# A dense mixture-of-experts stage on eight NeuronCores: the second product of each expert turned round, its passes summed in PSUM, and the gates worked out earlier

## The chip, the cores and the metric

The kernel runs on the 8 NeuronCores of one Trainium2 chip, 4 on each die. The batch of 32 sequences is split over the cores, 4 to each; the cores run the same program and exchange nothing. The metric is the device time in microseconds (us) of the slowest core, for one launch.

## What is computed

The reference is four transformer blocks in a row on x (32 sequences x 112 tokens x 256 numbers) with a context of 375 tokens for each sequence. The change is in the feed-forward part of the second block, where every token passes through a shared expert and through all of 8 experts, of which two count for it:

```python
def moe_ffn(x, gate_w, exp_w1, exp_w2, sh_w1, sh_w2):
    xf = x.reshape(-1, d)
    sh = jax.nn.silu(jnp.einsum('nd,hd->nh', xf, sh_w1))
    sh = jnp.einsum('nh,dh->nd', sh, sh_w2)
    logits = jnp.einsum('nd,ed->ne', xf, gate_w)
    topk_vals, topk_idx = jax.lax.top_k(logits, K)
    topk_gates = jax.nn.softmax(topk_vals, axis=-1)
    gates = jnp.zeros((n, E)).at[jnp.arange(n)[:, None], topk_idx].set(topk_gates)
    h = jax.nn.silu(jnp.einsum('nd,ehd->neh', xf, exp_w1))
    eo = jnp.einsum('neh,edh->ned', h, exp_w2)
    sel = jnp.einsum('ned,ne->nd', eo, gates)
    return (sh + sel).reshape(b, s, d)
```

Here d = 256, the hidden width is 1024, E = 8 and K = 2. The input is the RMS norm of x, and the result is added to x.

## The kernel before

A core holds its 4 x 112 = 448 tokens in SBUF through the whole program: `x_all`, 112 partitions (the tokens of a sequence) by 4 sequences by 256. The program has a part for attention blocks, then `experts` (the part that changes), then a second part for attention and feed-forward blocks. Each part is a block of its own: all engines meet at its end before the next part starts.

Every product is computed as three matmuls in fp32r, by `split_product` (L181 of the profile): both operands are split into a high part and the rest (H and L in the tiles' names), and H by H, H by L and L by H are summed in PSUM. So each weight matrix and each activation is first copied to its high part by ScalarE (`high`, L1451), and VectorE subtracts that from the original (`low`, L1500).

`experts` makes 9 passes, the shared expert (p = 0) and the 8 experts. In each pass:

- the first product, `hidden(p, k)` for k = 0..7: 128 of the 1024 hidden numbers by all 448 tokens, 6 matmuls of 448 columns (weights stationary), into one of the PSUM banks 0 to 3. ScalarE applies Silu twice to that bank (L1471), once to `MOEhf` (two buffers) and once, rounded, to `MOEhH`; VectorE takes the difference into `MOEhL` (L1579).
- the second product, `output(p, n)` for n = 0..3: the 112 tokens of sequence n are the stationary side, the second weight matrix (256 columns) is moving: 24 matmuls of 256 columns into PSUM bank 4 or 5, 96 in a pass. VectorE multiplies each result by the gate of the expert, one number per token and so per partition, and adds it to `x_all` (`add_output`, L1567; L1562 for the shared expert, which has no gate). Before `output(p, n)` with n of 2 or 3 (and, for p > 0, with n = 1) TensorE waits for additions of VectorE that free its bank (semaphore `y_acc`).

The order of TensorE is written by hand: two `hidden` of pass p + 1, the four `output` of pass p, then the other six `hidden` of pass p + 1. VectorE, in a pass: 8 differences, `low` of the w1 of pass p + 2, `add_output(p, 0)`, `low` of the w2 of pass p + 1, the other three `add_output`, and in passes 1 to 4 the moments of one context (L1552, L1555), which the next part needs. SyncE's queue loads weights into one staging buffer for each of w1 and w2 (L1438, 1 MB each), as soon as `low` has read the last ones, and between them the contexts of passes 3 to 6 (L312), each of which waits for moments of VectorE. The gates come from the logits (L1652, on TensorE, after the fourth `hidden` of pass 0), `two_best` on VectorE at the end of the differences of pass 0, an Exp on ScalarE (L1482), and `set_gates` after the additions of pass 0.

In the last pass the first context is normalised, transposed (L1666) and split for the next part (L1487, L1492, L1601). The part ends with `all_rstd`, a chain of 16 small VectorE operations on the new x.

## Time and profile before

| | |
|---|---|
| three runs | 867.67, 871.35, 898.58 us; median 871.35 us |
| the profiled execution | 867.95 us |
| span of its slowest core, core 3 | 866.2 us |
| spans of the eight cores | 849.9 to 866.2 us |
| TensorE busy, VectorE busy, ScalarE busy on core 3 | 82%, 63%, 50% |

The span runs from the first to the last instruction of a core; the time of the execution is 1.75 us more than the longest span. All rows below are of core 3 unless one says otherwise. Times at the left of a timeline row are from the start of the span. `experts` stands at 315 to 526 us.

### The profile page before, as it was taken

The page shows a single profiled execution, that of the slowest core. Times are in us where ns is not written, and L with a number is a line of the kernel's source. Part 1 is how long each engine was busy: PE and PEld are TensorE (multiplying, and loading weights), DVE is VectorE, ACT ScalarE, POOL GpSimd, SP SyncE. Part 2 cuts the span into 40 slices and gives each one's busy share as a digit, 9 for nine tenths or more (in the row PEclk, how much of TensorE's full clock was granted, in tenths as well). Part 3 has the DMA queues.
Part 4 walks back from the last instruction along what each step waited for, and adds up shares of the span by engine and source line. Part 5 has one row for each costly group of instructions (what it writes and reads, how often), then busy time and mean ns, then how long its engine had stood idle before and what let it go on. Part 6 is the DMA issues. An engine that isn't in the chain of part 4 may idle for free. (4 is left out here: it accounts for less than half of the span.)

```text
span 866.2 us, 15895 instructions; the slowest of 8 cores (849.9 to 866.2 us)
## 1 busy us (share of the span) xinstructions
PE 712.8 (82%) x5746; PEld 622.2 (72%) x5746; DVE 541.9 (63%) x1571; ACT 433.8 (50%) x935; POOL 83.7 (10%) x82
## 2 busy tenths in 40 slices
PE   0549889887889849999999995787889898698786
PEld 0547678776777639998999994666668877576575
DVE  5636667565778576655557436566758547586673
ACT  3324547342455446555554444564675356365673
POOL 4420100012120000000000002200001002110010
PEclk9967979666999869999999998799989769897899
DMA  5686643348765023333442103987201536866300
GB/s 162 209 159 151 141 76 82 99 88 175 167 156 128 14 65 118 115 99 116 115 115 98 50 1 93 214 177 171 49 2 58 120 84 133 162 122 155 74 2 22
DMA packets 87149, 93.89 MB, mean 108 GB/s; under 512 B 56488, under 2 KB 81440, under 8 KB 83616
## 3 DMA queue, kind: packets, MB, share of 16 engines
q1 hardware_dynamic: 86096, 91.87, 44.8%
q8 instruction: 47, 0.77, 0.4%
q10 hardware_dynamic: 976, 1.00, 0.4%
q14 instruction: 30, 0.25, 0.1%
HBM read 72.50 MB, written 20.35 MB: 107 GB/s over the span
## 5 line engine op out<-in xcount | busy, mean ns | idle before, releaser
L1305 PE MATMUL psum<-kS,qS 128*112 128x376 f32 (+1 forms) x384 | 125.7, 400 | 54.7 <-DMA qS<-q_scratch 32.4
L1305 PEld LDWEIGHTS psum<-kS,qS 128*112 128x112 f32 x384 | 68.7, 211 | 80.3 <-DMA qS<-q_scratch 34.5
L1331 PE MATMUL psum<-qS,kS 128*125 128x224 f32 (+1 forms) x448 | 96.1, 317 | 9.5 <-DVE qS L1120 3.8
L1331 PEld LDWEIGHTS psum<-qS,kS 128*125 128x125 f32 (+1 forms) x448 | 76.2, 203 | 26.2 <-DVE qS L1120 8.5
L1104 DVE TENSOR_REDUCE L2mx<-psum 112x1 f32<-112x375 f32 x128 | 66.2, 542 | 39.9 <-PE psum L1305 38.4
L181 PE MATMUL psum<-MOEw2H,MOEhH 128*112 128x256 f32 x288 | 81.2, 282 | 3.8 <-DVE x_all L1567 3.8
L181 PE MATMUL psum<-MOEw2L,MOEhH 128*112 128x256 f32 x288 | 80.9, 281 | 0.0
L181 PE MATMUL psum<-MOEw2H,MOEhL 128*112 128x256 f32 x288 | 80.8, 281 | 0.0
L1000 ACT ACTIVATE L2P<-psum 125x448 f32<-125x448 f32 (+1 forms) x112 | 57.0, 544 | 35.5 <-PE psum L1331 23.4
L1471 ACT ACTIVATE MOEhf<-psum 128x448 f32<-128x448 f32 x72 | 39.9, 554 | 68.9 <-PE psum L181 65.0
L1000 ACT ACTIVATE L0P<-psum 125x448 f32<-125x448 f32 (+1 forms) x112 | 57.0, 545 | 28.1 <-PE psum L1337 20.2
L1100 DVE CUSTOM_DVE_ANT_0 L0junk<-psum,L0mb 112x112 f32<-112x112 f32 (+1 forms) x128 | 47.2, 404 | 21.2 <-PE psum L1305 20.9
L1579 DVE TENSOR_TENSOR MOEhL<-MOEhf,MOEhH 128x448 fp32r<-128x448 f32 x72 | 44.2, 622 | 25.8 <-ACT MOEhH L1471 25.8
L181 PE MATMUL psum<-MOEhnH,MOEw1H 128*128 128x448 f32 x144 | 54.1, 375 | 4.6 <-DVE MOEhnL L1511 4.6
L181 PEld LDWEIGHTS psum<-MOEw2H,MOEhH 128*112 128x112 f32 x288 | 50.5, 175 | 4.8 <-DVE x_all L1567 4.7
L181 PE MATMUL psum<-MOEhnL,MOEw1H 128*128 128x448 f32 x144 | 53.7, 373 | 0.0
L181 PE MATMUL psum<-MOEhnH,MOEw1L 128*128 128x448 f32 x144 | 53.5, 372 | 0.0
L181 PEld LDWEIGHTS psum<-MOEw2L,MOEhH 128*112 128x112 f32 x288 | 50.5, 175 | 0.2
L181 PEld LDWEIGHTS psum<-MOEw2H,MOEhL 128*112 128x112 f32 x288 | 50.4, 175 | 0.0
L1104 DVE TENSOR_REDUCE L0mx<-psum 112x1 f32<-112x375 f32 x64 | 33.4, 542 | 26.4 <-PE psum L1305 25.6
L906 POOL TENSOR_TENSOR x_all<-x_all,row 112x256 f32<-112x256 f32 x24 | 25.4, 1057 | 178.9 <-DVE L2xn L1057 174.5
L1471 ACT ACTIVATE MOEhH<-psum 128x448 fp32r<-128x448 f32 x72 | 39.7, 551 | 0.0
(266 smaller groups left out, 1857.1 us busy)
## 6 DMA issues: line engine op xcount, KB each, us to landing
kS<-k_scratch SPq DMA_DIRECT2D x32, 376.0 KB, 7.3
w1f<-ffn_w_dram SPq DMA_DIRECT2D x9, 1024.0 KB, 8.4
w2f<-ffn_w_dram SPq DMA_DIRECT2D x9, 1024.0 KB, 5.4
qS<-q_scratch SPq DMA_DIRECT2D x48, 168.0 KB, 3.5
k_scratch<-L0kHL SPq DMA_DIRECT2D x32, 188.0 KB
kS<-k_scratch SPq DMA_DIRECT2D x32, 188.0 KB, 8.2
k_scratch<-L2kHL SPq DMA_DIRECT2D x32, 188.0 KB
attn_w<-attn_w_dram SPq DMA_DIRECT2D x5, 1024.0 KB, 5.2
```

The lines of the kernel that those rows point to most:

```text
L181: ins = pe.matmul(out, lhsT[a], rhs[b], start=first and n == 0, stop=last and n == 2)
L906: pool.tensor_tensor(x[:, un.n, :], x[:, un.n, :], y.row(m, "b2" if y.ffn else "bo", S), ALU.add)\
L1000: act.activation(P[0:y.KS, i, kt, 4 * quad:4 * quad + 4, :], PS[0:y.KS, k % 2, 0:4 * S].rearrange("p (j s) -> p j s", j=4), ACT.Exp)\
L1100: ins = dve.tensor_tensor_reduce(out=junk[:, k % 2, j * y.KEYS:(j + 1) * y.KEYS], in0=sc, in1=mb[:, un.par, 0:y.KEYS], scale=1.0, scalar=- ...
L1104: ins = dve.reduce_max(mx[:, h:h + 1], sc, AX.X)
L1305: ins = pe.matmul(PS[0:S, 2 + k % 2, n * y.KP:(n + 1) * y.KP], qS[:, un.par, h // 2, h % 2, :], kS[:, un.par, h // 2, 0:y.KP], start=n == ...
L1331: ins = pe.matmul(PS[0:y.KS, k % 2, 2 * S * n:2 * S * (n + 1)], kS[:, un.par, j, kt * y.KS:(kt + 1) * y.KS], qS[:, un.par, j, :, :], start ...
L1471: ins = act.activation(dst, PS[:, k % 4, 0:TOK], ACT.Silu)
L1579: dve.tensor_tensor(hT[1][:, k, :], hf[:, k % 2, :], hT[0][:, k, :].bitcast(F32), ALU.subtract)\
```

## The change

It does these things in `experts`:

- **The second product is turned round.** `output(p, c)` for c = 0, 1: 128 of the 256 output numbers are the stationary side (the weights), the 448 tokens of `MOEhH` and `MOEhL` are moving: 24 matmuls of 448 columns, 48 in a pass. The banks 4 and 5 are opened in pass 0 and closed in pass 8, so all 9 passes are summed in PSUM. `add_output` is gone, with `y_acc`.
- **The gate moves to the hidden side.** A gate is now one number per column. `pick` (8 x 8 x 128, from the identity, L1468) and two matmuls of 448 columns (`gate_rows`, high and low part of the gates, 8 partitions) put the gates of expert p on all 128 partitions of bank 6 or 7. VectorE multiplies each `MOEhf` by them (`gated`, 8 for each of the 8 experts). ScalarE now applies Silu once, from PSUM to `MOEhf` (four buffers), and then copies `MOEhf` to `MOEhH` with Identity (L1484), SBUF to SBUF, after the gate.
- **The gates come early.** Logits ahead of the first `hidden`, `two_best` ahead of `low("w2", 0)`, Exp and `pick` ahead of the first Silu, `set_gates` after the first difference of pass 0, four transposes of the gates (L1692) after the eighth `hidden` of pass 0, then their split by ScalarE (L1491) and VectorE.
- **The end.** The sums are transposed (8 numbers x tokens): ScalarE copies the two banks to SBUF (L1506, L1508), TensorE transposes 128x112 pieces (L1717, 8 of them), VectorE adds them to `x_all` (L1631, 4). The difference `cL` of the context (L1634) moves behind `all_rstd`.
- `MOExn` shares the memory of `MOEhf`, and the transposed result that of `MOEhnf`.

```diff
@@ scalar
+            act.wait_ge(*sg.at("gdiff", 0))
+            act.activation(ge[:, :], gd[:, :], ACT.Exp).then_inc(sg["gexp"], 1)
+            act.activation(pick[:, :, :], ident[0:E, 0:E].unsqueeze(2).broadcast_to([E, E, 128]), ACT.Identity)\
+               .then_inc(sg["pick_hi"], 1)
...
             for p in range(npass):
+                silu(p, 0)
+                silu(p, 1)
+                if p:
+                    act.wait_ge(*sg.at("y_psum", p - 1))
                 for k in range(HC):
...
-                    for dst in (hf[:, k % 2, :], hT[0][:, k, :]):
-                        ins = act.activation(dst, PS[:, k % 4, 0:TOK], ACT.Silu)
-                    ins.then_inc(sg["h_hi"], 1)
+                    act.wait_ge(*(sg.at("h_gate", 0, (p - 1) * HC + k + 1) if p else sg.at("h_act", p, k + 1)))
+                    act.activation(hT[0][:, k, :], hf[:, k % 4, :], ACT.Identity).then_inc(sg["h_hi"], 1)
+                    if k + 2 < HC:
+                        silu(p, k + 2)
@@ vector
+            def gated(p, k):
...
+                dve.tensor_tensor(hf[:, k % 4, :], hf[:, k % 4, :], PS[:, 6 + p % 2, 0:TOK], ALU.mult)\
+                   .then_inc(sg["h_gate"], 1)
...
+            for p in range(1, npass):
+                gated(p, 0)
                 for k in range(HC):
+                    if k + 1 < HC:
+                        gated(p, k + 1)
+                    split_hidden(p, k)
                 if p + 2 < npass:
                     low("w1", p + 2)
-                add_output(p, 0)
                 if p + 1 < npass:
                     low("w2", p + 1)
-                for n in range(1, B):
-                    add_output(p, n)
@@ tensor
-                if n >= 2 or p:
-                    pe.wait_ge(*sg.at("y_acc", p, n - 1))
                 for hc in range(HC):
...
-                    ins = split_product(pe, PS[0:S, 4 + n % 2, 0:D], [part[:, hc, n * S:(n + 1) * S] for part in hT],
-                                        [part[:, hc, :] for part in w["w2"][p % 2]], hc == 0, hc == HC - 1)
+                    ins = split_product(pe, PS[:, 4 + c, 0:TOK],
+                                        [part[:, hc, c * 128:(c + 1) * 128] for part in w["w2"][p % 2]],
+                                        [part[:, hc, :] for part in hT], p == 0 and hc == 0,
+                                        p + 1 == npass and hc == HC - 1)
...
+                pe.matmul(PS[:, 6 + p % 2, 0:TOK], pick[:, p - 1, :], gH[:, :], start=True, stop=False)
+                pe.matmul(PS[:, 6 + p % 2, 0:TOK], pick[:, p - 1, :], gL[:, :], start=False, stop=True)\
+                  .then_inc(sg["g_psum"], 1)
...
+            for n in range(B):
+                pe.wait_ge(*sg.at("y_sb", 0))
+                if n >= 2:
+                    pe.wait_ge(*sg.at("x_new", 0, n - 1))
+                for c in range(C):
+                    ins = pe.transpose(PS[0:S, 6 + n % 2, c * 128:(c + 1) * 128], yT[:, c, n * S:(n + 1) * S], ident[:, :])
+                ins.then_inc(sg["yt_psum"], 1)
```

What this does to the order of the instructions shows at two places. On TensorE, where pass p + 1 has had its first two `hidden` and the second product of pass p begins. Before (w1 and w2 are the weights, the digit their buffer, h the hidden numbers, hn the normalised tokens):

```order
L181 MATMUL psum<-MOEhnL,MOEw1H1 128x448
L181 MATMUL psum<-MOEhnH,MOEw1L1 128x448
L181 MATMUL psum<-MOEw2H0,MOEhH 112x256
L181 MATMUL psum<-MOEw2L0,MOEhH 112x256
L181 MATMUL psum<-MOEw2H0,MOEhL 112x256
L181 MATMUL psum<-MOEw2H0,MOEhH 112x256
```

and now, with the gates (`gH`, `gL`) and `pick`:

```order
L181 MATMUL psum<-MOEhnL,MOEw1H1 128x448
L181 MATMUL psum<-MOEhnH,MOEw1L1 128x448
L1671 MATMUL psum<-MOEgH,MOEpick 128x448
L1672 MATMUL psum<-MOEgL,MOEpick 128x448
L181 MATMUL psum<-MOEhH,MOEw2H0 128x448
L181 MATMUL psum<-MOEhL,MOEw2H0 128x448
L181 MATMUL psum<-MOEhH,MOEw2L0 128x448
```

The two gate matmuls stand ahead of the second product, whose rows are now 128x448 with the weights as the stationary side (the names on the right are the moving, then the stationary side; `MOEhH` and `MOEw2H` have changed places).

On VectorE, one pass of an expert in which moments are taken, whole. Before:

```order
L1579 TENSOR_TENSOR MOEhL<-MOEhf,MOEhH 128x448 x8
L1500 TENSOR_TENSOR MOEw1L<-w1f,MOEw1H 128x2048
L1567 SCALAR_TENSOR_TENSOR x_all<-psum,MOEgates,x_all 112x256
L1500 TENSOR_TENSOR MOEw2L<-w2f,MOEw2H 128x2048
L1567 SCALAR_TENSOR_TENSOR x_all<-psum,MOEgates,x_all 112x256 x3
L1552 BN_STATS MOEcst<-ctx 125x6 x3
L1555 BN_AGGR cmv<-MOEcst 125x2 x3
```

and now, from the seventh multiplication of such a pass to the start of the next:

```order
L1581 TENSOR_TENSOR MOEhf<-MOEhf,psum 128x448
L1587 TENSOR_TENSOR MOEhL<-MOEhf,MOEhH 128x448
L1581 TENSOR_TENSOR MOEhf<-MOEhf,psum 128x448
L1587 TENSOR_TENSOR MOEhL<-MOEhf,MOEhH 128x448 x2
L1518 TENSOR_TENSOR MOEw1L<-w1f,MOEw1H 128x2048
L1518 TENSOR_TENSOR MOEw2L<-w2f,MOEw2H 128x2048
L1570 BN_STATS MOEcst<-ctx 125x6 x3
L1573 BN_AGGR cmv<-MOEcst 125x2 x3
L1581 TENSOR_TENSOR MOEhf<-MOEhf,psum 128x448 x2
L1587 TENSOR_TENSOR MOEhL<-MOEhf,MOEhH 128x448
```

The four additions are gone; 8 multiplications stand among the 8 differences, the one for k + 1 ahead of the difference for k, and two at the start of a pass ahead of its first difference.

## Rows read from the trace of the kernel before

**Rows 1.** The page: span, and granted clock in 40 slices.

```profile
span 866.2 us, 15895 instructions; the slowest of 8 cores (849.9 to 866.2 us)
...
PEclk9967979666999869999999998799989769897899
```

**Rows 2.** Stretches: start:end, length, busy us (count) of PE PEld DVE ACT POOL, clock.

```profile
360.00:381.00 21.00, 21.00 (x146) 20.28 (x145) 12.33 (x20) 9.85 (x18) 0.00 (x0) 1.00 0.41 112
```

**Rows 3.** Timeline of TensorE: first matmul of three half passes (start us, us).

```profile
470.10 0.28 PE L181 MATMUL psum<-MOEw2H,MOEhH 128*112 128x256 f32 x1
...
481.37 0.37 PE L181 MATMUL psum<-MOEhnH,MOEw1H 128*128 128x448 f32 x1
...
491.09 0.28 PE L181 MATMUL psum<-MOEw2H,MOEhH 128*112 128x256 f32 x1
```

**Rows 4.** Waits, 322 to 522: who, for whom, total us, times, longest.

```profile
DVE MOEhL L1579 <- ACT MOEhH L1471: 25.8, 58, 1.6
...
ACT MOEw1H L1451 <- DMA w1f<-ffn_w_dram: 14.6, 5, 3.8
...
PE psum L181 <- DVE x_all L1567: 3.8, 4, 1.5
```

**Rows 5.** Timeline where a weight load lands late: queue, ScalarE, VectorE, TensorE.

```profile
395.53 0.57 SPq L1438 DMA_DIRECT2D w1f<-ffn_w_dram  x1
...
405.60 1.92 ACT L1451 ACTIVATE MOEw1H<-w1f 128x2048 fp32r<-128x2048 f32 x1 [3.84 <-DMA w1f<-ffn_w_dram]
...
407.56 2.29 DVE L1500 TENSOR_TENSOR MOEw1L<-w1f,MOEw1H 128x2048 fp32r<-128x2048 f32 x1 [5.13 <-ACT MOEw1H L1451]
...
410.30 0.37 PE L181 MATMUL psum<-MOEw2H,MOEhH 128*112 128x256 f32 x1 [1.46 <-DVE x_all L1567]
```

**Rows 6.** Core 6: passes, columns as in rows 2, and its span.

```profile
360.00:512.00 152.00, 151.25 (x1027) 145.42 (x1026) 85.31 (x138) 79.33 (x135) 0.00 (x0) 1.00 0.27 87
...
core 6: 863.1 us, clock 0.883
```

**Rows 7.** Timeline, the start of experts.

```profile
320.94 1.28 ACT L1471 ACT_TABLE_LOAD   x1
...
322.00 0.74 PE L181 MATMUL psum<-MOEhnH,MOEw1H 128*128 128x448 f32 x1 [4.56 <-DVE MOEhnL L1511]
...
324.64 0.55 ACT L1471 ACTIVATE MOEhf<-psum 128x448 f32<-128x448 f32 x1 [2.42 <-PE psum L181]
...
327.67 0.36 PE L181 MATMUL psum<-MOEhnH,MOEw1H 128*128 128x448 f32 x1
...
329.50 1.65 PE L1652 MATMUL psum<-MOEgw,MOEhnf 128*112 128x8 f32 x16
```

**Rows 8.** Timeline of VectorE: gates and one addition, pass 0.

```profile
337.79 0.18 DVE L1516 COPY MOElgs<-psum 112x32 f32<-112x32 f32 x1
...
338.90 0.37 DVE L1527 CAST MOEtopf<-MOEtopi 112x2 f32<-112x2 uint32 x4
...
342.61 0.42 DVE L1562 TENSOR_TENSOR x_all<-psum,x_all 112x256 f32<-112x256 f32 x1
...
350.32 0.16 DVE L1532 TENSOR_SCALAR MOEg<-MOEg 112x4 f32<-112x4 f32 x1
...
352.49 0.38 DVE L1546 TENSOR_TENSOR MOEgates<-MOEone,MOEtwo 112x8 f32<-112x8 f32 x4
```

**Rows 9.** Timeline of VectorE: moments, then two differences.

```profile
393.89 1.07 DVE L1552 BATCH_NORM_STATS2 MOEcst<-ctx 125x6 f32<-125x256 f32 x3
...
395.09 1.12 DVE L1579 TENSOR_TENSOR MOEhL<-MOEhf,MOEhH 128x448 fp32r<-128x448 f32 x2
```

**Rows 10.** Timeline of VectorE: the end of experts.

```profile
519.41 0.93 DVE L1601 TENSOR_TENSOR cL<-w2f,cH 128x750 fp32r<-128x750 f32 x1
...
521.88 0.48 DVE L1567 SCALAR_TENSOR_TENSOR x_all<-psum,MOEgates,x_all 112x256 f32<-112x256 f32 x1 [1.54 <-PE psum L181]
...
526.17 0.16 DVE L258 SCALAR_TENSOR_TENSOR rs<-root 112x4 f32<-112x4 f32 x1
```

More of the change, by code:

```diff
@@ L1405, in experts @@
              for which in wide}
-        xn = sb("xn", [S, B, D])
         hnf = sb("hnf", [128, B, C, S])
+        yT = hnf[:, :, :, :].rearrange("p n c s -> p (n c s)").rearrange("p (c t) -> p c t", c=C)
         hn = [sb("hnH", [128, C, TOK], F32R), sb("hnL", [128, C, TOK], F32R)]
-        hf = sb("hf", [128, 2, TOK])
+        hf = sb("hf", [128, 4, TOK])
+        xn = hf[0:S, :, :].rearrange("p a t -> p (a t)")[:, 0:B * D].rearrange("p (n d) -> p n d", n=B)
+        pick = sb("pick", [E, E, 128], F32R)
+        gH, gL = sb("gH", [E, TOK], F32R), sb("gL", [E, TOK], F32R)
         hT = [sb("hH", [128, HC, TOK], F32R), sb("hL", [128, HC, TOK], F32R)]
@@ L1479, in _ @@
                     high("w2", p + 1)
-                if p == 0:
-                    act.wait_ge(*sg.at("gdiff", 0))
-                    act.activation(ge[:, :], gd[:, :], ACT.Exp).then_inc(sg["gexp"], 1)
             for k in range(3):
@@ L1574, in _ @@
                 split_x(n)
+            two_best()
             low("w2", 0)
[L1576 to L1590 removed]
+            for k in range(HC):
+                split_hidden(0, k)
+                if k == 2:
+                    low("w1", 1)
+                if k == 0:
+                    set_gates()
+            dve.wait_ge(*sg.at("g_hi", 0))
+            dve.tensor_tensor(gL[:, :], PS[0:E, 6, 0:TOK], gH[:, :].bitcast(F32), ALU.subtract).then_inc(sg["g_lo"], 1)
+            low("w2", 1)
+            low("w1", 2)
+            for p in range(1, npass):
+                gated(p, 0)
+                for k in range(HC):
+                    if k + 1 < HC:
+                        gated(p, k + 1)
+                    split_hidden(p, k)
                 if p + 2 < npass:
                     low("w1", p + 2)
[L1593 removed]
                 if p + 1 < npass:
                     low("w2", p + 1)
[L1596 to L1605 removed]
+                if p <= B:
                     context_moments(p - 1)
@@ L1609, in _ @@
                     wide_root(dve, sg, "c_root_step", m["cmv"][:, :, 1], croot, m["crs"][:, :])
-            all_rstd(dve, sg, m, lambda n: sg.at("y_acc", npass - 1, n + 1))
+                if p + 1 == npass:
+                    dve.wait_ge(*sg.at("w2_lo", p))
+                    dve.wait_ge(*sg.at("ctx_in0", 0))
+                    dve.wait_ge(*sg.at("c_root_step", 0))
+                    for k in range(3):
+                        normalised_context(dve, m, 0, 0, k, cxn).then_inc(sg["cxn"], 1)
+            for n in range(B):
+                dve.wait_ge(*sg.at("yt_psum", 0, n + 1))
+                dve.tensor_tensor(x[:, n, :], PS[0:S, 6 + n % 2, 0:D], x[:, n, :], ALU.add).then_inc(sg["x_new"], 1)
+            all_rstd(dve, sg, m, lambda n: sg.at("x_new", 0, n + 1))
+            dve.wait_ge(*sg.at("c_hi", 0))
+            dve.tensor_tensor(m["cL"][:, :, 0:SC], cxT[:, :, :], m["cH"][:, :, 0:SC].bitcast(F32),
+                              ALU.subtract).then_inc(sg["c_lo"], 1)
         @block.tensor
@@ L1643, in _ @@
                 ins.then_inc(sg["f_xt_psum"], 1)
+            pe.wait_ge(*sg.at("gates_in", 0))
+            for n in range(B):
+                pe.wait_ge(*sg.at("f_xt_sb", 0, n + 1))
+                for c in range(C):
+                    ins = pe.matmul(PS[0:S, 7, n * E:(n + 1) * E], hnf[:, n, c, :], gw[:, c, :], start=c == 0,
+                                    stop=c == C - 1)
+                ins.then_inc(sg["lg_psum"], 1)
             pe.wait_ge(*sg.at("f_lo", 0))
@@ L1646, in _ @@
                 hidden(0, k)
-                if k == 3:
-                    pe.wait_ge(*sg.at("gates_in", 0))
-                    for n in range(B):
-                        for c in range(C):
-                            ins = pe.matmul(PS[0:S, 7, n * E:(n + 1) * E], hnf[:, n, c, :], gw[:, c, :],
-                                            start=c == 0, stop=c == C - 1)
-                        ins.then_inc(sg["lg_psum"], 1)
+            pe.wait_ge(*sg.at("gates_set", 0))
+            for n in range(B):
+                ins = pe.transpose(PS[0:E, 6, n * S:(n + 1) * S], gates[:, n, :], ident[0:S, 0:S])
+            ins.then_inc(sg["g_tpsum"], 1)
             for p in range(npass):
```

94 lines of the change are left out of this document (44 added, 50 removed).

## The prediction

> **What bounds the kernel now.** I read the page first, then the stretches of time, the waits and the timeline of the passes. The page gives a span of 866.2 us and a granted clock of nine tenths or more through the middle of it [rows 1]. In a pass of the experts TensorE is busy 21.00 us of 21.00 at clock 1.00, its level of 2.4 GHz, VectorE 12.33 us and ScalarE 9.85 us [rows 2]. So here a matmul saved is time saved, until VectorE is full. The other thing to see is that TensorE waits 4 times, 3.8 us in all, for additions to x (L1567) [rows 4]. One case shows why: a weight load issued at 395.53 lets ScalarE start its copy only at 405.60, VectorE stands 5.13 us before its `low`, the addition queued behind that is late, and TensorE idles 1.46 us [rows 5].
>
> **The second product.** Three half passes of the timeline give the pace from start to start [rows 3]. 96 matmuls of 256 columns take 481.37 - 470.10 = 11.27 us, 117.4 ns each; 48 of 448 columns take 491.09 - 481.37 = 9.72 us, 202.5 ns each. The new second product is 48 matmuls of the second kind, with the same three-way split. A pass saves 11.27 - 9.72 = 1.55 us, and 9 passes save 14.0 us. All of it lies on TensorE's path, with nothing beside it.
>
> The Trainium skill ("TensorE: Matmul & The Clock Gate", Back-to-back issue gap) gives N/2.4 + 2.5 ns from start to start for N columns at full clock. By that a pass would save 96 x 109.2 - 48 x 189.2 ns = 1.40 us, and all passes 12.6 us. The rows disagree with it by 7% in both forms; I take the rows.
>
> **The waits for additions.** They go, since the sums stay in PSUM. Idle time is counted from the modelled end of a matmul, some 0.16 us after the next could have started (0.28 less 0.12 [rows 3]), so the gain on core 3 is 3.8 + 4 x 0.16 = 4.4 us [rows 4]. Core 6 has less: in 360 to 512 us its TensorE is idle only 152.00 - 151.25 = 0.75 us [rows 6], so it gains about 1.0 us. What could be late next is `w1_lo` for a `hidden`. From the issue of a load to the end of the moments that release the next one: 10.1 us to ScalarE's copy, 1.9 for it, 2 x 2.25 for the two `low` [rows 5], 1.2 for moments [rows 9] and some 0.3 for the context's issue, 18.0 us. That is less than the new pass (19.85 us, below), so I cost it at nothing; if the load is 3 us later, each of 4 passes loses about 1.2 us.
>
> **Gate matmuls.** 2 for each of 8 experts, 448 columns: 16 x 202.5 ns = +3.2 us, in TensorE's row. They have 8 partitions only, but the pace goes by columns; bounds 2.5 to 3.3. A pass is now 98 x 202.5 ns = 19.85 us.
>
> **VectorE and ScalarE in a pass.** A multiplication of 448 columns with one operand in PSUM isn't in the trace. An addition of 256 from PSUM took 0.42 us [rows 8], a `low` of 2048 took 2.29 [rows 5], two differences of 448 took 1.12 [rows 9]: 0.56 to 0.62 us each, and I take 0.60. With a handshake exposed at each (25.8 us over 58 waits, 0.44 [rows 4]) it would be up to 1.0. VectorE's pass is then 16 x 0.60 + 4.5 + 1.2 = 15.3 us of 19.85. ScalarE has 16 x 0.5 + 3.8 = 11.8 us. From the end of the second product of a pass, TensorE has 6 + 2 `hidden` and the gate matmuls (50 x 202.5 ns = 10.1 us) before it wants the first difference, and 4.3 us more before it wants the eighth. Hidden block 7 comes out at 7.3 us, its Silu, multiplication, copy and difference take 0.55 + 0.6 + 0.55 + 0.6 and three handshakes of 0.1 to 0.2: ready at about 10 us, wanted at 14.4. Slack 4 us. In the last pass two `hidden` fewer stand ahead: wanted at 7.3 + 4.3 = 11.6, slack 1.6. So nothing here sets the end.
>
> **The start.** Logits leave TensorE's row (1.65 us [rows 7]) for the gap ahead of 322.00. But a chain of other engines takes over. `two_best` (337.79 to 339.27, 1.5 us [rows 8]) begins at 321.9; Exp at 323.0, `pick` about 1.0, then the table load of 1.28 us [rows 7], so the first Silu is at 325.6, not 324.64. The first difference ends at 328.6, `set_gates` (350.32 to 352.87, 2.6 us [rows 8]) at 331.2, two more differences at 332.4, `low` of w1 of pass 1 at 335.2. TensorE wants it at 334.8 (half of the first product by 329.50 [rows 7], 24 x 0.2025, 0.4 for transposing gates): a wait of 0.4. Its two `hidden` end at 337.7, but five more differences and the low part of the gates are done at 339.0: a wait of 1.3. The first second product starts at 339.5. Before, it starts at 329.50 + 1.50 + 36 x 0.2025 = 338.3, measured at 338.5. So +1.0 us; bounds -2 (no waits, and an earlier rise of the clock) and +3.
>
> The clock is at 1.2 GHz from 322.00 to 327.67 [rows 7]; TensorE stands idle 4.56 us ahead of that. Logits in this gap may bring the rise forward, worth up to 2.7 us of TensorE, but the chain above then sets the time.
>
> The Trainium skill ("ScalarE: Activation LUTs", What ACT_TABLE_LOAD costs) adds a drain of 1.38 us to each switch of tables, 2.66 in all. By that the first Silu and the chain behind it would be 1.4 us later and the start would cost +2.4. No row here shows such a drain; I leave it out.
>
> **The end.** The last addition started at 521.88 and `all_rstd` ended at 526.33 [rows 10]; the next part waits for it. Now come a ScalarE copy of 448 columns (0.55 as a Silu from PSUM [rows 7]), two transposes (0.3, as 16 small matmuls take 1.65), then 4 additions of 0.42 [rows 8], of which the last two wait for a bank (+0.5), and handshakes of 0.1 to 0.2: the last addition ends about 3.2 us after TensorE's last matmul instead of 0.5. +2.7 us. `cL`, 0.93 us, ran beside matmuls and now runs behind `all_rstd` [rows 10]: +0.9. Together +3.6; bounds 3.0 and 4.8.
>
> **The sum.** Core 3: -14.0 - 4.4 + 3.2 + 1.0 + 3.6 = -10.6, a span of 855.6. Core 6: -14.0 - 1.0 + 7.8 = -7.2, a span of 855.9 from 863.1 [rows 6]. The slowest is then core 6; with the 1.75 us around the span, 857.6 us. I say 857.5, 1.2% below the profiled execution (867.95 us), whose time lies at the lower end of the runs shown; their median of 871.35 has one run at 898.58 in it, so I take no credit from it. About 2% is what a measurement of this kernel can tell from no change.
>
> **Rivals.**
> - *Handshakes exposed on VectorE.* For: 58 waits averaging 0.44 us. If each multiplication and each difference starts 0.87 us after the last, VectorE's pass is 16 x 0.87 + 5.7 + 0.5 = 20.1 to 20.4 us, 0.4 above TensorE's: 8 x 0.4 = +3.5, 861 us. Against: the order has the next multiplication between, and back to back differences go at 0.56. Chance 0.17.
> - *The start gains.* If the clock rises at once and no wait shows, -3.5: 854 us. For: TensorE is no longer idle ahead of its first product. Against: the chain of the start is VectorE's and ScalarE's. With it, any gain on cores not seen here; chance 0.15.
> - *The waits only move*, so the change doesn't do what it says there: late loads hold `hidden` by 1.5 us in 4 passes: 863.5 us. For: the 10.1 us to land [rows 5]. Against: the sum of 18.0. Chance 0.07.
> - *Slower: the chain for each hidden block runs in series.* Multiplication, copy and difference with three exposed handshakes take 0.6 + 0.55 + 0.6 + 3 x 0.25 = 2.5 us; 8 x 2.5 + 5.7 = 25.7 us a pass, 5.9 above TensorE's, 8 times: 857.5 + 47 = 904 us. It decides the sign from (21.0 - 5.7) / 8 = 1.9 us per block on. For: ScalarE may not copy before the second product of the last pass ends. Against: four `MOEhf` buffers and the order. Chance 0.03.
>
> **How the numbers follow.** The forecast has 0.58. Its own unknowns (start -3 to +2, end -0.6 to +1.2, pace of the gate matmuls -0.7) span 853.5 to 861; the first rival and half the third reach 863. Range 852 to 864. Faster by over 2% means below 853.9 by the median, 850.6 by the profile; only the second rival gets near: 0.13. Slower by over 2%: the last rival and part of what I don't see, 0.04. Within 2%: 0.83.
>
> **What would show it.** In the profile after: 48 matmuls of 448 columns as second product in 9.7 us with none of L1567's waits; a pass of 19.9 us; TensorE's waits on `MOEhL` near 0 (if not, VectorE is the bound, and its multiplication shows why); the first second product some 17.5 us after the first product started; 8.1 us from the last matmul to the end of `cL`. Wrong it would be if a pass takes over 20.5 us, if TensorE's clock in the passes is not 1.00, or if the start differs by over 2 us.

## The result, and the profile after

| | before | after | ratio |
|---|---|---|---|
| median of 20 runs each, us | 870.78 (864.92 to 898.58) | 862.36 (857.52 to 871.43) | 0.992 [0.990, 0.995] |
| profiled execution: slowest core's span, us | 866.2 (core 3) | 865.5 (core 2) | |
| spans of the other cores, us | from 849.9 | from 846.7 | |

The kernel got 0.8% faster. 862.36 us is inside the range of the forecast and 5 us above the time that it gave; the forecast named 2% as what the time alone can tell from no change. In some executions the cores of one die run at a lower granted clock and take some per cent longer; the medians here and below are of all runs, the ratios leave those executions out. The two profiled executions alone (866.2 and 865.5 us) would show next to nothing: the slowest of eight cores is a different one each time, and parts of the program that the change doesn't touch scatter by several microseconds. So below I read a *stage* on each core: from the start of the first product (first matmul `psum<-MOEhnH,MOEw1H`) to the first transposes of the next part (L1219). It is 202.1 to 206.1 us before (mean of eight cores 203.4), and after it is 196.1 to 196.5 us on cores 4, 6 and 7 and 198.6 to 199.2 us on the other five (mean of eight 197.9).

The page after, its span, its engines and the granted clock:

```profile
span 865.5 us, 15108 instructions; the slowest of 8 cores (846.7 to 865.5 us)
...
PE 712.7 (82%) x5342; PEld 609.5 (70%) x5342; DVE 566.3 (65%) x1604; ACT 438.5 (51%) x937; POOL 83.7 (10%) x82
...
PEclk9967977767989887999999997789999879877899
```

The same stretch of a pass as in [rows 2], with the same columns:

```profile
360.00:381.00 21.00, 21.00 (x103) 18.95 (x103) 15.67 (x27) 12.31 (x20) 0.00 (x0) 1.00 0.42 142
```

TensorE is still full at clock 1.00, with 103 matmuls instead of 146; VectorE went from 12.3 to 15.7 us of 21 and isn't full. The bound is the same engine as before.

Now the half passes, after, on core 6 (TensorE; start us, us), to set beside [rows 3]:

```profile
463.62 0.37 PE L181 MATMUL psum<-MOEhnH,MOEw1L 128*128 128x448 f32 x1
463.91 0.46 PE L1671 MATMUL psum<-MOEgH,MOEpick 8*128 8x448 f32 x1
464.22 0.36 PE L1672 MATMUL psum<-MOEgL,MOEpick 8*128 8x448 f32 x1
464.51 0.47 PE L181 MATMUL psum<-MOEhH,MOEw2H 128*128 128x448 f32 x1
464.82 0.37 PE L181 MATMUL psum<-MOEhL,MOEw2H 128*128 128x448 f32 x1
...
474.35 0.37 PE L181 MATMUL psum<-MOEhnH,MOEw1H 128*128 128x448 f32 x1
...
484.17 0.47 PE L1671 MATMUL psum<-MOEgH,MOEpick 8*128 8x448 f32 x1
```

The turned second product takes 474.35 - 464.51 = 9.84 us, and the pass 484.17 - 463.91 = 20.26 us, not 19.85. The first product is as before. What is too long is the joint: from the last matmul of the first product to the second of the second product there are gaps of 0.29, 0.31, 0.29 and 0.31 us from start to start where 0.20 each was expected.

The start, pass 0, core 2: ScalarE, VectorE and TensorE (in brackets the idle time ahead and what ended it):

```profile
331.80 0.20 ACT L1467 ACTIVATE MOEg<-MOEg 112x4 f32<-112x4 f32 x1 [2.18 <-DVE MOEg L1542]
331.91 1.04 ACT L1468 ACTIVATE MOEpick<-ident 8x1024 fp32r<-8x1024 f32 x1
332.97 1.28 ACT L1475 ACT_TABLE_LOAD   x1
334.26 0.54 ACT L1475 ACTIVATE MOEhf<-psum 128x448 f32<-128x448 f32 x1
335.59 0.54 ACT L1475 ACTIVATE MOEhf<-psum 128x448 f32<-128x448 f32 x1 [0.78 <-PE psum L181]
...
342.00 2.29 DVE L1518 TENSOR_TENSOR MOEw1L<-w1f,MOEw1H 128x2048 fp32r<-128x2048 f32 x1 [1.20 <-ACT MOEw1H L1455]
...
344.35 0.47 PE L181 MATMUL psum<-MOEhnH,MOEw1H 128*128 128x448 f32 x1 [0.73 <-DVE MOEw1L L1518]
347.80 0.44 PE L1671 MATMUL psum<-MOEgH,MOEpick 8*128 8x448 f32 x1 [0.75 <-DVE MOEgL L1604]
```

The first product began at 330.71, so the first second product (348.37) stands at +17.66 us; the forecast was +17.5, and the two waits of TensorE are there (0.73 and 0.75 us; 0.4 and 1.3 forecast). That the *reason* was only half right comes out in the experiments.

The end, core 2, from the last matmul of the expert part on, to set beside [rows 10]:

```profile
519.68 0.37 PE L181 MATMUL psum<-MOEhH,MOEw2L 128*128 128x448 f32 x1
520.08 0.54 ACT L1508 ACTIVATE MOEhnf<-psum 128x448 f32<-128x448 f32 x1 [2.66 <-PE psum L181]
520.68 0.65 PE L1717 MATMUL psum<-ident,MOEhnf 128*112 128x128 f32 x4 [0.63 <-ACT MOEhnf L1508]
521.14 0.76 DVE L1631 TENSOR_TENSOR x_all<-psum,x_all 112x256 f32<-112x256 f32 x2 [8.08 <-PE psum L1717]
...
522.15 0.76 DVE L1631 TENSOR_TENSOR x_all<-psum,x_all 112x256 f32<-112x256 f32 x2 [0.25 <-PE psum L1717]
...
526.72 0.16 DVE L258 SCALAR_TENSOR_TENSOR rs<-root 112x4 f32<-112x4 f32 x1
526.80 0.93 DVE L1634 TENSOR_TENSOR cL<-w2f,cH 128x750 fp32r<-128x750 f32 x1
```

From the last matmul to the end of `cL` 8.05 us pass; 8.1 was forecast. The *tail* of the stage is what follows the second product, up to L1219. Before (core 3) and after (core 2):

```profile
521.32 0.28 PE L181 MATMUL psum<-MOEw2H,MOEhH 128*112 128x256 f32 x1
521.44 0.28 PE L181 MATMUL psum<-MOEw2L,MOEhH 128*112 128x256 f32 x1
521.56 0.28 PE L181 MATMUL psum<-MOEw2H,MOEhL 128*112 128x256 f32 x1
...
528.11 0.64 PE L1219 MATMUL psum<-ident,L2xn 112*128 112x112 f32 x2 [6.27 <-DVE L2xn L1057]
```

```profile
529.51 0.64 PE L1219 MATMUL psum<-ident,L2xn 112*128 112x112 f32 x2 [7.06 <-DVE L2xn L1057]
```

From the very last matmul it is 6.55 us before and 9.83 after. Below, and in the expectations, I count it from the last matmul of high by high parts, which two others follow: 6.8 us before, 10.2 after.

VectorE in the passes (group of instructions, count, busy us, mean ns, idle ahead), core 2, 355 to 510 us:

```profile
L1587 DVE TENSOR_TENSOR MOEhL<-MOEhf,MOEhH 128x448 fp32r<-128x448 f32 x62 | 38.5, 620 | 27.8 <-ACT MOEhH L1484 27.1
L1581 DVE TENSOR_TENSOR MOEhf<-MOEhf,psum 128x448 f32<-128x448 f32 x63 | 38.3, 619 | 7.1 <-ACT MOEhf L1475 4.0
```

A multiplication with one side in PSUM takes 619 ns, where I took 600. A difference still waits 0.45 us on the mean for ScalarE's copy (27.8 us over 62), a multiplication 0.11. This costs TensorE nothing: the eighth difference of a pass ends 5.0 to 5.9 us before the first matmul that reads it, and 1.8 or 1.9 us before it in the last pass (4 and 1.6 were forecast). Neither L1567's waits of [rows 4] nor any wait of TensorE for `MOEhL` is left.

### The profile page after: what moved, and what is told of

Its sections match the earlier page's. It is cut to its first block and busy times, and to the rows that moved or that the text cites. A ratio compares the mean times of both kernels' runs of the same rounds, so it can differ in the third digit from the quotient of the medians.

```text
span 865.5 us, 15108 instructions; the slowest of 8 cores (846.7 to 865.5 us)
## 1 busy us (share of the span) xinstructions
PE 712.7 (82%) x5342; PEld 609.5 (70%) x5342; DVE 566.3 (65%) x1604; ACT 438.5 (51%) x937; POOL 83.7 (10%) x82
## 5 line engine op out<-in xcount | busy, mean ns | idle before, releaser
L1305 PE MATMUL psum<-kS,qS 128*112 128x376 f32 (+1 forms) x384 | 131.7, 417 | 58.9 <-DMA qS<-q_scratch 36.5
L1331 PE MATMUL psum<-qS,kS 128*125 128x224 f32 (+1 forms) x448 | 101.5, 332 | 9.2 <-DVE qS L1120 4.8
L1331 PEld LDWEIGHTS psum<-qS,kS 128*125 128x125 f32 (+1 forms) x448 | 82.8, 220 | 26.0 <-DVE qS L1120 8.4
L1484 ACT ACTIVATE MOEhH<-MOEhf 128x448 fp32r<-128x448 f32 x72 | 41.1, 572 | 55.9 <-PE psum L181 49.8
L181 PE MATMUL psum<-MOEhH,MOEw2H 128*128 128x448 f32 x144 | 53.8, 374 | 0.0
L181 PE MATMUL psum<-MOEhH,MOEw2L 128*128 128x448 f32 x144 | 52.9, 367 | 0.0
L181 PE MATMUL psum<-MOEhL,MOEw2H 128*128 128x448 f32 x144 | 52.9, 367 | 0.0
L1475 ACT ACTIVATE MOEhf<-psum 128x448 f32<-128x448 f32 x72 | 38.1, 541 | 16.2 <-PE psum L181 11.4
L1581 DVE TENSOR_TENSOR MOEhf<-MOEhf,psum 128x448 f32<-128x448 f32 x64 | 39.0, 619 | 7.2 <-ACT MOEhf L1475 4.0
L1120 DVE CAST qS<-psum 16x448 fp32r<-16x448 f32 x48 | 29.2, 608 | 17.0 <-PE psum L1315 16.5
L1013 ACT ACTIVATE qS<-psum 16x448 fp32r<-16x448 f32 x48 | 25.6, 534 | 19.6 <-PE psum L1315 18.4
```

The costliest lines, as they stand in the source:

```text
L181: ins = pe.matmul(out, lhsT[a], rhs[b], start=first and n == 0, stop=last and n == 2)
L1120: dve.tensor_copy(qS[0:16, un.par, 4 * k:4 * k + 4, 0, :], PS[0:16, BANK["NM", k, un.g], 0:S].unsqueeze(1).broadcast_to([16, 4, S]))\
L1305: ins = pe.matmul(PS[0:S, 2 + k % 2, n * y.KP:(n + 1) * y.KP], qS[:, un.par, h // 2, h % 2, :], kS[:, un.par, h // 2, 0:y.KP], start=n == ...
L1331: ins = pe.matmul(PS[0:y.KS, k % 2, 2 * S * n:2 * S * (n + 1)], kS[:, un.par, j, kt * y.KS:(kt + 1) * y.KS], qS[:, un.par, j, :, :], start ...
L1475: act.activation(hf[:, k % 4, :], PS[:, k % 4, 0:TOK], ACT.Silu).then_inc(sg["h_act"], 1)
L1484: act.activation(hT[0][:, k, :], hf[:, k % 4, :], ACT.Identity).then_inc(sg["h_hi"], 1)
```

## The experiments

Each ran beside runs of the kernel before on the same chip (its medians were 867.6, 867.4 and 867.7 us in the three sets). The stage is stated for each core at its own pace; *why there are two paces* is the last question. "Period" is the time from the first matmul of the first second product to the last high-by-high matmul of the last one, divided by 8; seven pairs of gate matmuls lie in it, the eighth stands ahead of it, in the start.

**The kernel after once more, as the reference of its set.**

> The changed kernel again, unedited, as the measure for the others on this chip. Its passes are 98 matmuls of 448 columns. Theory (the change costs what its instructions cost): ratio to the kernel before 0.992, a pass of 20.2 us on cores with 202.7 ns from matmul to matmul and 20.6 us on cores with 206.7 ns; about 0.9 us from the last first-product matmul to the second product for the two gate matmuls. Question put to this run: whether the 206.7 ns shows on the same cores as in the first profile (0, 1, 3, 5 and later 2). If it belongs to the cores, the same ones; if it is a state of an execution, others.

Median 861.0 us, ratio 0.992 [0.988, 0.995]. The stage is 196.1 to 196.6 us on six cores and 198.7 to 199.1 on two. The cores with the longer stage are others than in the first profile (1 and 3, where they were 0, 1, 2, 3 and 5), so it doesn't hang on the core.

**Context loads one pass later, in the kernel before.** This undoes nothing of the change; it takes away the cause that I gave for the waits of TensorE in [rows 5].

```diff
-                if 2 <= p - 1 < B + 2:
+                if 2 <= p - 2 < B + 2:
...
-                    sp.wait_ge(*sg.at("c_moments", 0, p - 2))
-                    load_context(sp, t, m, sg, (p - 1) % B, (p - 1) % 2, True)
+                    sp.wait_ge(*sg.at("c_moments", 0, p - 3))
+                    load_context(sp, t, m, sg, (p - 2) % B, (p - 2) % 2, True)
```

> The kernel before, with each of the four context loads one pass later in the weight queue, so that a weight load no longer stands behind a wait for moments. Theory A (the waits for additions come from late weight loads, through VectorE's queue): no wait of TensorE for L1567, 4.4 us less on the core that had 4 of them, 1 us on others, some 1 to 3 us on the slowest core: ratio 0.997 to 0.999. Theory B (they come from VectorE's own load): the waits stay, ratio 1.000.

All eight stages are 200.8 to 201.2 us; before they were 202.1 to 206.1. Of ScalarE's waits for weights (14.6 us, 5 times [rows 4]) one is left, on core 3 two; core 5:

```profile
ACT MOEw1H L1451 <- DMA w1f<-ffn_w_dram: 1.2, 1, 1.2
```

No wait of TensorE for L1567 is left either. So the late loads cost TensorE 1.1 us on core 6 and 5.1 on core 3, 2.3 on the mean of the cores, and this is what the change takes away with the additions. The median hardly moves (867.89 us, ratio 0.997 [0.994, 1.001]): 2.3 us is 0.3%.

**Gates and pick on 128 partitions.** The operands `pick`, `gH` and `gL` get 128 rows, of which all but 8 are zero; count and columns of the matmuls stay.

```diff
-        pick = sb("pick", [E, E, 128], F32R)
-        gH, gL = sb("gH", [E, TOK], F32R), sb("gL", [E, TOK], F32R)
+        pick = sb("pick", [128, E, 128], F32R)
+        gH, gL = sb("gH", [128, TOK], F32R), sb("gL", [128, TOK], F32R)
```

> The gates and pick stand on all 128 partitions, zeros beyond the eighth (filled by GpSimd, idle there), so each gate matmul has 128 rows like its neighbours. Theory A: the gaps of 0.29 to 0.31 us around the gate matmuls come from the switch between 8 and 128 rows, so they fall to 0.20 to 0.21 us, a pass is 0.28 us shorter, 8 passes 2.2 us: ratio to before about 0.990. Theory B: they come from what the instruction waits for (semaphores of the neighbouring rows), and stay: ratio 0.992, gaps unchanged.

The same joint as above, now on core 1 of this kernel:

```profile
457.75 0.37 PE L181 MATMUL psum<-MOEhnH,MOEw1L 128*128 128x448 f32 x1
457.95 0.36 PE L1677 MATMUL psum<-MOEgH,MOEpick 128*128 128x448 f32 x1
458.16 0.36 PE L1678 MATMUL psum<-MOEgL,MOEpick 128*128 128x448 f32 x1
458.36 0.36 PE L181 MATMUL psum<-MOEhH,MOEw2H 128*128 128x448 f32 x1
```

Every gap is 0.20 us again. The period falls from 21.10 to 20.73 us, and the stage from 196.3 to 193.5 us at the faster pace. Reading *more* rows is cheaper. In the rows of the kernel after, a matmul that changes between 128 and 8 partitions, and the one after it, start 0.1 us late each, 0.4 us for a pair of gate matmuls; 8 x 0.37 us over seven pairs is 0.42. Median 859.8 us, ratio 0.990 [0.982, 0.997].

**No gates at all.** It leaves out the gate matmuls and the 64 multiplications, and the hidden numbers go on ungated.

```diff
-                gated(p, 0)
...
-                    if k + 1 < HC:
-                        gated(p, k + 1)
...
-                if p < npass - 1:
-                    gate_rows(p + 1)
```

> Leaves out the 64 multiplications by the gates and the 16 gate matmuls; the sum of all experts is then not weighted. Theory A (TensorE is the bound, VectorE covered): only the gate matmuls count, 8 x 0.9 us, and the wait for the gates' low part in pass 0, 0.8 us: 8 us less than the changed kernel, ratio about 0.983; pace from matmul to matmul as in the changed kernel on the same kind of core. Theory B (the multiplications slow TensorE's reads from SBUF): the 206.7 ns vanishes on all cores too, another 3 us: ratio 0.979.

The period is 20.38 us, the stage 189.3 us (faster pace), and the three times that the ratio uses are 853.0, 854.4 and 858.0 us, ratio 0.982 [0.973, 0.991]. The pass is 19.46 us (core 1), so with gates it costs 20.26 - 19.46 = 0.80 us more: 8 pairs are 6.4 us, where the prediction had 3.2. The start gains too, to +15.7 to +16.3 us, as the wait for `gL` goes with them. The slower pace shows on five cores although VectorE multiplies nothing, so the multiplications aren't its cause: that theory falls.

**One gate matmul.** High gates in rows 0 to 7 and low gates in rows 32 to 39 of one operand of 128 rows, `pick` with ones at both places.

```diff
-                pe.matmul(PS[:, 6 + p % 2, 0:TOK], pick[:, p - 1, :], gH[:, :], start=True, stop=False)
-                pe.matmul(PS[:, 6 + p % 2, 0:TOK], pick[:, p - 1, :], gL[:, :], start=False, stop=True)\
+                pe.matmul(PS[:, 6 + p % 2, 0:TOK], pick[:, p - 1, :], gHL[:, :], start=True, stop=True)\
```

> The kernel after with the two gate matmuls of a pass made one: the high gates stand in rows 0 to 7 and the low gates in rows 32 to 39 of one 128-row operand, the rest are zeros, and the pick matrix has its ones in both places, so one matmul of 448 columns on all 128 partitions gives the sum. Theory A (a gate matmul costs the pace of a full one when it has 128 partitions, and a switch to a matmul of 8 partitions and back cost about 0.1 us each): against gate128 each of eight passes loses one matmul, 0.20 us, so the period from one second product to the next is 20.53 us at the fast pace (20.92 at the slow), the stage from the first product's start to the next part's first transposes is 191.5 us fast (194.8 slow), 1.6 us shorter. Theory B (what was lost was a fixed cost of changing the weights' source per block, whatever the partitions, and gate128 gained by chance of the pace): the period stays at 20.7 us or falls by less than 0.1. Pick now takes two operations on ScalarE, 2.1 us instead of 1.04, so the first second product starts about 1 us later than in the kernel after: this eats 1 of the 1.6 us, stage 192.5 us.

Period 20.55 us (20.53 expected) and 20.94 at the slower pace (20.92). The median of two runs is 854.4 us, ratio 0.985 [0.978, 0.991]. But ScalarE's second `pick` operation cost *nothing*: the first second product stands at +16.9 to +17.5 us, the stage is 191.7 to 192.3 us. So my chain through `pick` isn't what holds the start.

**`pick` ahead of the exponential**, on top of one gate matmul.

```diff
+            act.activation(pick[:, :, :], ident[:, 0:E].unsqueeze(2).broadcast_to([128, E, 128]), ACT.Identity)\
+               .then_inc(sg["pick_hi"], 1)
...
             act.wait_ge(*sg.at("gdiff", 0))
             act.activation(ge[:, :], gd[:, :], ACT.Exp).then_inc(sg["gexp"], 1)
```

> As gateone, and the pick matrix is written on ScalarE ahead of the exponential, while ScalarE waits for VectorE's router (2.2 us of waiting in the profile after), instead of behind it. Theory A (the start of the first second product hangs on the chain exponential, pick, table load, first Silu, first high parts, high part of w1 of pass 1, low part on VectorE): the first Silu comes 1.0 us earlier than in the kernel after and 2.1 us earlier than in gateone, and the first second product stands at +16.3 to +16.7 us from the first product's start instead of +17.7 (gateone +18.7). Theory B (the start hangs on VectorE: the router's comparisons, set_gates and the low part of w1, whatever ScalarE does): the first second product stays at +17.5 us or later.

Theory A falls. The first second product stays at +17.1 to +17.6 us (median of two runs 858.6 us, ratio 0.989 [0.983, 0.996]). The second Silu waits for the second block of a TensorE that is still at 1.2 GHz (its wait ended by `PE psum` in the start rows above), with `pick` behind the exponential or ahead of it: it starts 4.9 us after the first product in both (core 2 of the kernel after, core 4 here), and the table load hides behind that.

**The split of the context ahead of the last additions, too.**

```diff
+            dve.wait_ge(*sg.at("c_hi", 0))
+            dve.tensor_tensor(m["cL"][:, :, 0:SC], cxT[:, :, :], m["cH"][:, :, 0:SC].bitcast(F32),
+                              ALU.subtract).then_inc(sg["c_lo"], 1)
             for n in range(B):
                 dve.wait_ge(*sg.at("yt_psum", 0, n + 1))
```

> As start, and the split of the next part's context operand (cH on ScalarE, cL on VectorE) is done ahead of the last copies and additions of the expert part instead of behind them. The profile after shows cL at 526.80 for 0.93 us on VectorE between the reciprocal root and the next part's first work. Theory A: the tail from the last second-product matmul to the next part's first transposes falls from 10.2 to 9.3 us; with one gate matmul and the earlier pick the stage is 190.2 us at the fast pace, 193.4 at the slow, against 196.2 and 198.8 after, and the median is 5.5 to 6.5 us below the kernel after, about 854 us, ratio to before 0.982 to 0.985. Theory B (the low part takes VectorE from the context normalisation, so the last transposes come later): tail 10 us or more, ratio 0.985 to 0.988.

The tail is 9.4 to 9.6 us, the stage 190.7 to 191.4 (one core at the slower pace 194.0). Median 854.34 us against 867.35 before: ratio 0.987 [0.982, 0.992], 1.3 to 1.5% below before. Against the kernel after, which ran on another chip, the median is 6.7 us lower and the mean over all cores 5.8 us (852.6 to 846.8); the intervals of the two ratios overlap.

**w1 and the gates of the shared expert's pass earlier.**

```diff
-                    if p == 0 and k == 2:
+                    if p == 0 and k == 1:
                         high("w1", 1)
...
             for k in range(HC):
+                if k == HC - 1:
+                    pe.wait_ge(*sg.at("gates_set", 0))
...
                 hidden(0, k)
```

The last block of the first product now stands behind the gates' transposes; their high part follows ScalarE's sixth block, their low part VectorE's sixth, and the low part of w1 VectorE's second.

> As allthree, and in the pass of the shared expert the split of w1 of the next pass is done one block of the hidden layer earlier on ScalarE and VectorE (behind the second high part, not the third), and the gates are transposed ahead of the last block of the first product instead of behind it, with their high and low parts behind the sixth block's. In start and allthree moving pick changed nothing at the start: TensorE waits 0.67 us for the low part of w1 (VectorE, itself kept by ScalarE's high part 0.9 us) and 0.86 us for the gates' low part. Theory A (these two waits are what the start costs over the 16.1 us that the first product and the two blocks of the next one take): the first second product comes at +15.5 to +16.0 us from the first product's start instead of +17.0 to +17.6, the stage is 189.2 to 189.7 us at the fast pace instead of 190.8 to 191.4, the median about 1.5 us lower than allthree. Theory B (the chain is bound by the first Silus, which wait for TensorE at the half clock, and the waits only move to the first low parts of the hidden layer): +17 us as before, stage 190.8 or more.

The first second product comes at +15.3 to +15.8 us, the stage is 189.1 to 189.7 us at the faster pace and 192.5 or 192.6 at the slower. TensorE, core 1:

```profile
337.55 0.55 PE L1701 MATMUL psum<-ident,MOEgates 112*8 112x112 f32 x4
341.98 0.44 PE L1681 MATMUL psum<-MOEgHL,MOEpick 128*128 128x448 f32 x1 [0.22 <-DVE MOEgHL L1614]
```

The two waits are gone but for 0.22 us: theory A. The whole kernel doesn't show it: its median is 860.25 us, ratio 0.989 [0.984, 0.995], which overlaps the one of the kernel before it in this list. In the profiles, the part behind the stage was 335.2 us on the mean of the cores here and 331.4 there, with the same code in both. The mean over all cores of the runs that went into the comparison, which averages that scatter, is 846.7 us here and 846.8 there, and 858.7 and 858.0 for the runs of before beside them. Whether the 1.7 us of the stage reach the end stays open.

**The second pace: a break of 256 columns**, in the kernel with 128 partitions.

```diff
+                pe.matmul(PS[:, 6 + p % 2, 0:256], pick[:, p - 1, :], gH[:, 0:256], start=True, stop=True)
                 pe.matmul(PS[:, 6 + p % 2, 0:TOK], pick[:, p - 1, :], gH[:, :], start=True, stop=False)
```

> As gate128, with one more matmul of 256 columns ahead of the gate matmuls of each pass, whose result the gate matmul overwrites. It costs at least 0.12 us per pass by the 117 ns that such a matmul takes in the kernel before, 0.9 us over eight. The kernel before, in which products of 448 and of 256 columns alternate, never shows the second pace of 206.7 ns between matmuls of 448 columns, while the kernels after show it on 2 to 5 cores. Theory A (the second pace arises in an unbroken row of matmuls of 448 columns, and a shorter one sets the rhythm anew): no core shows 206 to 207 ns for longer than one pass, all eight stages are at 194.0 us plus or minus 0.4. Theory B (the shorter matmul has nothing to do with it): 2 to 5 cores again keep 206.7 ns over the stage, with stages 3 us apart, 194.1 and 197.2.

Theory B. Four cores keep 206.7 ns over the stage (197.2 to 197.5 us), four 202.7 (194.1 to 194.7); median 861.0 us, ratio 0.992 [0.988, 0.995]. One matmul of 256 columns in a pass doesn't end the slower pace. The expectation's premise, that the kernel before never shows it, is wrong: see the last section.

**The second pace: a pause in each pass**, on top of the kernel with the context split early.

```diff
                     gate_rows(p + 1)
+                    pe.wait_ge(*sg.at("h_act", p + 1, 2))
                 output(p, 0)
```

> As allthree, with one wait more in each of eight passes: TensorE waits behind the gate matmul for the second Silu of the block before it, so it pauses about 0.6 to 0.9 us per pass (the last product's pipeline 0.4, the Silu 0.55, less what TensorE had to do anyway); the stage gets 5 to 7 us longer. The question is the second pace of 206.7 ns. In all kernels so far it changed only where TensorE started again after a wait, at the first second product above all, and then stayed for the whole stage. Theory A (which of the two paces holds is settled anew each time TensorE starts after a wait): nearly every core shows both paces in turn, with changes at several of the eight pauses, a quarter to a half of the passes at 206.7 ns, and the cores' stages lie close together. Theory B (it is settled once per stage, or by something outside the program): each core keeps one pace from the first second product to the last.

My size for the pause was wrong by far: the stage grew by 46 to 50 us, to 237.3 to 240.8 (one run, 904.45 us). One pause on core 5:

```profile
391.56 1.90 ACT L1460 ACTIVATE MOEw1H<-w1f 128x2048 fp32r<-128x2048 f32 x1
393.36 1.89 ACT L1460 ACTIVATE MOEw2H<-w2f 128x2048 fp32r<-128x2048 f32 x1
...
395.16 0.96 ACT L1483 ACTIVATE MOEhf<-psum 128x448 f32<-128x448 f32 x2
...
396.17 0.74 PE L181 MATMUL psum<-MOEhH,MOEw2H 128*128 128x448 f32 x1 [3.68 <-ACT MOEhf L1483]
```

and the granted clock after it (columns as in [rows 2]):

```profile
396.40:400.40 4.00, 4.00 (x11) 3.57 (x12) 3.83 (x9) 0.00 (x0) 0.00 (x0) 0.50 0.37 76
```

The Silu stands on ScalarE behind both weight copies (1.90 and 1.89 us), which I had forgotten; TensorE idles 3.7 us and then runs at 0.50, 1.2 GHz. A wait's price is what is queued ahead of its releaser, plus what the clock takes afterwards.

On the question it answers well. Between the pauses lie 56 stretches of 96 matmuls on the eight cores. 19 run at the slower pace and 37 at the faster, in mixed order on each core (core 5: slow, slow, fast, slow, fast, fast, fast; core 1: seven fast), and a change falls on a pause. So a pause can change the pace, by nothing that I find in the program, and between the pauses here it stays: theory A. That it changes *only* where TensorE starts after a wait, as the expectation says of the earlier kernels, isn't so: see the last section.

## Why the prediction was right, and where it was not

The terms, measured at the faster pace and free of late loads (stage 201.0 us before, by the kernel with later context loads, 196.3 after):

| term | predicted, us | measured, us | from |
|---|---|---|---|
| second product | -14.0 | -15.0 | first second product to last: 178.0 to 163.0 (no gates) |
| gate matmuls | +3.2 | +6.4, of which 0.7 stand in the next line | pass 20.26 - 19.46, 8 times |
| start | +1.0 | +1.1, with its gate pair | +16.2 to +17.3 |
| end | +3.6 | +3.5 | tail 6.8 to 10.2 or 10.3 (+3.3 from the very last matmul) |
| sum | -6.2 | -4.7 | stage 201.0 to 196.3 |
| waits for additions | -4.4 core 3, -1.0 core 6 | -5.1, -1.1 | before against later context loads |
| slower pace | not foreseen | +2.6 on 2 to 5 cores | 198.9 - 196.3 |

- **What bounds**: right. TensorE is full before and after, and every matmul saved was time saved.
- **Second product**: right in kind, 1.0 us too small. I had read one half pass, 11.27 us; over eight passes of the kernel with later context loads it is 11.26 to 11.38 us, 11.34 on the mean, and the last one, in which the context is transposed, saves more. The rule of the Trainium skill ("TensorE: Matmul & The Clock Gate", Back-to-back issue gap), which the page states for an isolated matmul, would have had 12.6: the rows are further from it than the forecast, with 202.7 ns or even 206.7 per matmul of 448 columns, where it gives 189.2.
- **Waits for additions**: right in place, in cause (the late loads, by the kernel with later context loads) and in size on both cores.
- **Gate matmuls**: the term that was mis-sized, by half. "They have 8 partitions only, but the pace goes by columns; bounds 2.5 to 3.3": with 128 partitions a gate matmul does start 0.20 us after the last like its neighbours of 448 columns, but with 8 each change of partitions delays the next two starts by 0.1 us, four per pass, 0.4 us. The bounds were too narrow because I took the nearest row, a matmul of 128 partitions, for both ends. The kernel with zeros up to 128 rows shows it: 0.37 us per period back.
- **Pace**: "48 matmuls of the second kind" at 202.5 ns holds on a part of the cores. On the others the same instructions go at 206.7 ns. This could be seen in the kernel before, on five cores, in the shared expert's pass (last section); the row that I read the pace from (core 3, from 481.37 on) is at the faster one.
- **Start**: the size came out (+17.1 to +17.7 for 17.5), the working did not hold in full. The first Silu was late by `pick` and the table load as forecast, but moving `pick` or doubling it changed nothing. What TensorE waits for is `low` of w1 and the low part of the gates, and the way to them goes over blocks computed at 1.2 GHz. On the table load the Trainium skill ("ScalarE: Activation LUTs", What ACT_TABLE_LOAD costs) adds a drain of 1.38 us; the row of 332.97, 1.28 us long, stands 0.02 us behind `pick` and is followed by the Silu at 334.26, so this trace doesn't show one.
- **End**: right, 8.05 for 8.1 us.
- **The time**: 857.5 was 10.4 below the profiled execution of before. The medians differ by 8.4 us, and on the chip of the first set by 6.6 us. The rest is level: I started from 867.95, and the median of 20 runs of before is 870.78. By core the sum came out less well than by the median: the stage of core 6 fell by 6.1 us, where 7.2 was forecast, and that of core 3 by 6.9, where it was 10.6, for core 3 had the gate matmuls and the slower pace against it. The mean over all cores fell by 5.8 us (858.4 to 852.6, first set). That the slowest core's median fell by more, and that 862.36 lies inside the range by 1.6 us, is in part luck.
- **Rivals**: the handshakes show at the differences (0.45 us each) and not at the multiplications, and VectorE doesn't bound (15.7 of 21 us); the start didn't gain (the clock rises 5.7 us after the first product's start, as before); the waits didn't move to `hidden` (ScalarE waits once for a weight load in the stage, 3.2 us on core 2, and TensorE for none); and the chain for a block isn't in series, with a slack of 5 us where 4 was forecast.

## What to carry to other kernels

- Where a narrow matmul stands between wide ones, try zero rows up to the full 128 partitions, and stack two narrow ones into one: by the period this turned 5.8 us (8 x (21.10 - 20.38)) into 1.4 (8 x (20.55 - 20.38)) here.
- Measure a change of half a percent on the stage it touches, core by core, and take away stalls by an experiment of their own first. The slowest core's total moved 0.7 us between the two profiles, while the mean stage of the eight moved by 5.4 (203.35 to 197.95).
- Before an edit is credited with shortening a chain, move one link of it in both directions; here `pick` was on the chain by the order and not by the time.

## What the hardware did that I had not expected

- **A change from 128 partitions to 8 and back costs.** Start to start 0.29, 0.31, 0.29 and 0.31 us around two matmuls of 8 partitions; 0.20 or 0.21 with 128 partitions. The fourth late start lies between two matmuls of 128 partitions, so it isn't only the narrow ones that are late. Not every change costs: the transposes of the context, on 125 partitions, stand between matmuls of 128 in the last pass (core 1 of the kernel after), and the two starts after them take 0.315 us together, no more than one transpose (0.106) and one matmul of 448 columns (0.207). Where between 8 and 125 partitions it begins, and whether it goes by the change or by the narrow matmul, no run here tells.
- **A second, steady pace.** At granted clock 1.00 matmuls of 448 columns start every 202.7 ns or every 206.7 ns. After, at the same time, core 6 and core 2:

```profile
470.09 0.36 PE L181 MATMUL psum<-MOEhH,MOEw2H 128*128 128x448 f32 x1
...
473.94 0.37 PE L181 MATMUL psum<-MOEhL,MOEw2H 128*128 128x448 f32 x1
```

```profile
472.06 0.37 PE L181 MATMUL psum<-MOEhH,MOEw2H 128*128 128x448 f32 x1
...
475.99 0.37 PE L181 MATMUL psum<-MOEhL,MOEw2H 128*128 128x448 f32 x1
```

Both are 19 steps: 3.85 us, 202.6 ns each, and 3.93 us, 206.8 ns each. It cost 2.6 us of a stage.

The kernel before has it too. On five of its cores (3 to 7) the matmuls of 448 columns between the logits of the shared expert's pass and the first second product go at 206.5 to 206.7 ns, here core 6, 19 steps in 3.93 us:

```profile
337.12 0.37 PE L181 MATMUL psum<-MOEhnH,MOEw1L 128*128 128x448 f32 x1
...
341.05 0.37 PE L181 MATMUL psum<-MOEhnH,MOEw1H 128*128 128x448 f32 x1
```

Behind the 96 matmuls of 256 columns that follow, all five are at the faster pace, and of all later first products one, on core 3, goes in part at the slower one. In the kernel after nothing so long breaks the row of matmuls of 448 columns, and on the five cores with the slower pace it stays to the last pass, where it ends on each behind the transposes of the context.

Nor does it need a pause to change. In the kernel after, core 2, TensorE doesn't idle from 384 to 394 us, and the pace changes across a pair of gate matmuls:

```profile
384.13 0.36 PE L181 MATMUL psum<-MOEhnL,MOEw1H 128*128 128x448 f32 x1
...
387.98 0.36 PE L181 MATMUL psum<-MOEhnH,MOEw1L 128*128 128x448 f32 x1
388.27 0.46 PE L1671 MATMUL psum<-MOEgH,MOEpick 8*128 8x448 f32 x1
...
389.58 0.37 PE L181 MATMUL psum<-MOEhH,MOEw2H 128*128 128x448 f32 x1
...
393.51 0.37 PE L181 MATMUL psum<-MOEhL,MOEw2H 128*128 128x448 f32 x1
```

19 steps take 3.85 us ahead of the pair and 3.93 behind it. In the kernel after and all that came from it the pace changes only where a pause, or something else than a matmul of 448 columns of the two products, breaks the row; in the kernel before it also changed once inside a row (core 3). Not each break changes it: 19 of 56 stretches between pauses were slow, and the single matmul of 256 columns left four cores slow. That VectorE's multiplications bring it on was tried and isn't so. Whether whole second products of 256 columns keep it away, as the kernel before suggests, was not tried, and the cause stays open.
